# The routed experts' weights are rounded and split inside attention's last two pairs

### Which function is being tuned?

```python
def ffn(x, w_router, we1, we3, we2, ws1, ws3, ws2):
    xt = x.reshape(T, D)
    probs = softmax(xt @ w_router, axis=-1)
    top_w, top_i = top_k(probs, 4)
    top_w = top_w / sum(top_w, axis=-1, keepdims=True)
    cw = zeros((T, E)).at[arange(T)[:, None], top_i].add(top_w)
    g = silu(einsum('td,edh->teh', xt, we1)) * einsum('td,edh->teh', xt, we3)
    moe_out = einsum('teh,ehd->td', g * cw[:, :, None], we2)
    shared = silu(xt @ ws1) * (xt @ ws3) @ ws2
    return shared / 5 + moe_out * (4 / 5)

xn = layernorm(x)
x = x + attention(xn, ...) + ffn(xn, ...)
```

### What was edited?

The high parts of the routed weights get a place that is allocated ahead of attention's buffers and lies over those of attention that are not read any more when they are written; the first block of tokens for the shared expert (`xg`), which had been loaded there ahead of time, is now loaded in the feed-forward stage. ScalarE rounds one or two experts' weights behind the exponentials of given steps of pairs 30 and 31, VectorE splits four of them between the side maxima of pair 30 and the others in pair 31, and the loops at the begin of the feed-forward stage go. The places of a pair in `stack` move by one, so that those read last lie elsewhere. The loads of the raw weights are issued one pair earlier.

```diff
@@ -59,6 +59,9 @@
 BANK = [(m - WIDE_FROM) % 4 if WIDE_FROM <= m < WIDE_TO else m % 2 for m in range(NPART)]
 PROJECT_AT = 6
 NB = 3
+ROUND_AT = {(2, 3): (0,), (2, 4): (1,), (2, 5): (2,), (2, 6): (3,), (2, 7): (4, 5), (1, 0): (6,), (1, 1): (7, 8),
+            (1, 2): (9,), (1, 3): (10,), (1, 4): (11,), (1, 5): (12, 13), (1, 6): (14,), (1, 7): (15,)}
+SPLIT_AT = {14: 0, 17: 1, 20: 2, 23: 3}
 
 
 def wait(eng, sem, count):
...
@@ -101,8 +104,9 @@
         x_rows = x.rearrange("b (t p) d -> (b t) p d", p=P)
         out_tiles = out.rearrange("b (g t p) d -> (b g) p t d", p=P, t=GT)
 
-        with nc.sbuf_tensor("xg", [P, 2, 2, DC, GRP], F32R) as xg:
+        with nc.sbuf_tensor("we_hi", [P, NX, WCOL], F32R) as we_hi:
             pass
+        we_rounded, we_split = sem("we_rounded"), sem("we_split")
         with ExitStack() as early:
             v_all = early.enter_context(nc.sbuf_tensor("v_all", [P, T // P, D], F32))
 
...
@@ -606,12 +610,12 @@
                 q, k = h * DH, (2 + h) * DH
                 for src, row, place, at in ((qk_hi, q, Q[h], 0), (qk_lo, q, Q[h], DH), (qk_hi, q, Q[h], 2 * DH),
                                             (qk_hi, k, K[h], 0), (qk_hi, k, K[h], DH), (qk_lo, k, K[h], 2 * DH)):
-                    sp.dma_start(stack[at:at + DH, p, place, :].bitcast(F32),
+                    sp.dma_start(stack[at:at + DH, (p + 1) % NB, place, :].bitcast(F32),
                                  src[row:row + DH, :].bitcast(F32)).then_inc(stacked, 16)
 
         def place_max(n, p):
             sp.wait_ge(max_turned, n + 1)
-            sp.dma_start(stack[STK:STK + 1, p, 0:2, :].rearrange("r h s -> r (h s)").bitcast(F32),
+            sp.dma_start(stack[STK:STK + 1, (p + 1) % NB, 0:2, :].rearrange("r h s -> r (h s)").bitcast(F32),
                          max_row[:].bitcast(F32)).then_inc(max_placed, 16)
 
         def store(n, p):
...
@@ -675,20 +679,19 @@
             step(n, n % NB)
         n = TRIPS * NB + 1
         step(n, n % NB, weights=False)
-        step(n + 1, (n + 1) % NB, weights=False, saves=False)
-
+        stack_pair(NPAIR - 1, (NPAIR - 1) % NB)
         sp.wait_ge(tokens_saved, 16 * (T // P))
         load_late(0)
         load_late(1)
-        step(n + 2, (n + 2) % NB, stack_next=False, weights=False, saves=False)
+        step(n + 1, (n + 1) % NB, stack_next=False, weights=False, saves=False)
+        load_token(NPAIR - 1, (NPAIR - 1) % NB)
         load_late(2)
         load_late(3)
         load_late(4)
+        step(n + 2, (n + 2) % NB, stack_next=False, weights=False, saves=False)
         sp.dma_start(wo_late, late_weights[0].rearrange("(c p) n -> p c n", p=P)).then_inc(wo_loaded, 16)
         step(n + 3, (n + 3) % NB, stack_next=False, weights=False, place=False, saves=False)
 
-        sp.wait_ge(v_staged, NPAIR)
-        sp.dma_start(xg[:, 0].bitcast(F32), xT_dram[0]).then_inc(xg_loaded, 16)
         store(NPAIR - 1, (NPAIR - 1) % NB)
 
     @block.gpsimd
...
@@ -836,8 +839,8 @@
             q0 = c * P
             while q0 < S:
                 q1 = min((q0 // GRP + 1) * GRP, S)
-                last = nc.tensor.matmul(ps[:, q0:q1], stack[0:STK + 1, p, K[h], c * P:(c + 1) * P],
-                                        stack[0:STK + 1, p, Q[h], q0:q1], start=True, stop=True)
+                last = nc.tensor.matmul(ps[:, q0:q1], stack[0:STK + 1, (p + 1) % NB, K[h], c * P:(c + 1) * P],
+                                        stack[0:STK + 1, (p + 1) % NB, Q[h], q0:q1], start=True, stop=True)
                 q0 = q1
             last.then_inc(scored, 1)
 
...
@@ -936,10 +939,24 @@
             nc.scalar.activation(probs[:, s % NP, c * P:S], ps_s[h][:, c * P:S], ACT.Exp, scale=SCALE
                                  ).then_inc(exped, 1)
 
+        def round_late(e):
+            if e % WB == 0:
+                act.wait_ge(raw_loaded[e // WB], 16 * (2 * DC + 1))
+            if e == 0:
+                act.wait_ge(v_staged, NPAIR)
+                act.wait_ge(projected, 2 * NPAIR)
+                act.wait_ge(w_split, NPAIR)
+                act.wait_ge(stacked, 192 * NPAIR)
+            if e == 14:
+                act.wait_ge(scored, NSTEP * (NPAIR - 2))
+            nc.scalar.activation(we_hi[:, e], w_late[:, e], ACT.Copy).then_inc(we_rounded, 1)
+
         def step(n, projects=True):
             for c in range(QB):
                 for h in range(2):
                     exp(n, c, h)
+                for e in ROUND_AT.get((NPAIR - n, c), ()):
+                    round_late(e)
                 if projects and c == 1:
                     round_weights(n + 3)
             if projects:
...
@@ -1016,6 +1033,11 @@
             nc.vector.tensor_tensor(o_b[:], turned[:, :, 2 * DH:3 * DH],
                                     rlam[:].unsqueeze(2).broadcast_to([P, QB, DH]), ALU.mult).then_inc(ob_done, 1)
 
+        def split_late(e):
+            dve.wait_ge(we_rounded, e + 1)
+            nc.vector.tensor_tensor(w_late_lo[:, e], w_late[:, e], we_hi[:, e].bitcast(F32), ALU.subtract
+                                    ).then_inc(we_split, 1)
+
         def step(n, p, sides=True, projects=True, turns=True):
 
             if turns:
...
@@ -1023,8 +1045,13 @@
             if sides:
                 for m in range(NPART):
                     side_maxima(n + 1, (p + 1) % NB, m)
+                    if n == NPAIR - 2 and m in SPLIT_AT:
+                        split_late(SPLIT_AT[m])
                 join_maxima(n + 1, (p + 1) % NB)
                 negate_max(n + 1)
+            else:
+                for e in range(len(SPLIT_AT), E):
+                    split_late(e)
             copy_out(n)
             if projects:
                 low_part(n + 3, 0)
...
@@ -1064,14 +1091,14 @@
...
-                 xg, xg_loaded, o_free, ident, rms_eps, gate, rows, tile_expert, slots, slot_out, scattered, padded):
+                 w_hi, w_rounded, w_split, xg_loaded, o_free, ident, rms_eps, gate, rows, tile_expert, slots, slot_out, scattered, padded):
-    sb("xg_place", [P, 2, 2, DC, GRP], F32R)
-    w_hi = sb("we_hi", [P, NX, WCOL], F32R)
+    sb("we_hi_place", [P, NX, WCOL], F32R)
+    xg = sb("xg", [P, 2, 2, DC, GRP], F32R)
...
@@ -1171,7 +1198,7 @@
         load_residual(0)
         sp.wait_ge(x_loaded, 16)
         load_residual(1)
-        sp.wait_ge(xg_loaded, 16)
+        load_tokens(0)
         load_tokens(1)
         for i in range(NPR):
             if i + 4 < NPR:
...
@@ -1286,8 +1313,6 @@
                 if e == 2 and g + 1 < NG:
                     root(g + 1)
 
-        for e in range(E):
-            round_weights(e)
         round_slots(0)
         round_slots(1)
         silu_slots(0)
...
@@ -1419,8 +1444,6 @@
                     scale(g + 1)
                 low_part(g, e)
 
-        for e in range(E):
-            split_weights(e)
         split_slots(0)
         split_slots(1)
         middle_slots(0)
```

More of the change, by code:

```diff
@@ L120, in build @@
                 attention(nc, ctx, wqk, pair_weights, xT, xT_dram, v_all, ident, lam_sum, o_dram,
-                          (woT, we1, we3, we2, ws1, ws3, ws2), w_raw, wo_raw, raw_loaded, wo_loaded, xg, xg_loaded,
+                          (woT, we1, we3, we2, ws1, ws3, ws2), w_raw, w_lo, we_hi, wo_raw, raw_loaded, wo_loaded, we_rounded, we_split,
                           o_free, x_rows, mean_std, rows, slots, scattered,
@@ L125, in build @@
             feed_forward(nc, ctx, x_tiles, out_tiles, o_dram, xT_dram, w_raw, wo_raw, w_lo, wo_lo, raw_loaded,
-                         wo_loaded, xg, xg_loaded, o_free, ident, rms_eps, gate, rows, tile_expert, slots, slot_out,
+                         wo_loaded, we_hi, we_rounded, we_split, xg_loaded, o_free, ident, rms_eps, gate, rows, tile_expert, slots, slot_out,
                          scattered, padded)
@@ L519, in attention @@
 def attention(nc, ctx, wqk, pair_weights, xT, xT_dram, v_all, ident, lam_sum, o_dram,
-              late_weights, w_late, wo_late, raw_loaded, wo_loaded, xg, xg_loaded, o_free, x_rows, mean_std,
+              late_weights, w_late, w_late_lo, we_hi, wo_late, raw_loaded, wo_loaded, we_rounded, we_split, o_free, x_rows, mean_std,
               rows, slots, scattered, blank, padded):
@@ L814, in side @@
                 pe.wait_ge(side_max, NPART * n + before + 1)
-            last = nc.tensor.matmul(part_bank(n, m)[:, 0:k1 - k0], stack[0:STK, p, Q[h], i * P:(i + 1) * P],
-                                    stack[0:STK, p, K[h], k0:k1], start=True, stop=True)
+            last = nc.tensor.matmul(part_bank(n, m)[:, 0:k1 - k0], stack[0:STK, (p + 1) % NB, Q[h], i * P:(i + 1) * P],
+                                    stack[0:STK, (p + 1) % NB, K[h], k0:k1], start=True, stop=True)
             last.then_inc(side_scores, 1)
@@ L1107, in feed_forward @@
     ps_ys = lambda i: ps_y[:, (i % 2) * 2:(i % 2) * 2 + 2, :]
-    w_rounded, w_split, wo_rounded, wo_split = (sem(n) for n in ("we_rounded", "we_split", "wo_rounded", "wo_split"))
```

(1 more changed line is left out.)

### What did one profiled run look like?

The page is one execution under the profiler, slowest core; times in us unless marked ns, Lnnn a source line. Parts: engine busy times, 40 slices in busy tenths (PEclk is TensorE's granted clock), DMA queues, the critical chain, the costliest instruction groups (busy, mean ns, idle before and its releaser), DMA issues. The chain is left out here.

```text
span 1403.9 us, 22717 instructions
## 1 busy us (share of the span) xinstructions
PE 1256.4 (89%) x6756; PEld 808.4 (58%) x6756; DVE 879.1 (63%) x2312; ACT 612.0 (44%) x1061; POOL 534.7 (38%) x993
## 2 busy tenths in 40 slices
PE   5537999999999999999999999893899999999994
PEld 4424454454454454544544544441798999888884
DVE  7675666666666666666666666544455555478875
ACT  3203444444444444343444444345466566444441
POOL 0011444544544544534444444553000000277775
PEclk9857999999999999999999999986899999999997
DMA  7516335345344344354353353367354555346663
GB/s 224 208 26 158 87 98 134 86 106 128 88 112 119 91 112 115 95 120 103 98 124 99 95 134 84 110 211 232 113 169 155 188 175 173 122 160 226 219 230 102
DMA packets 155781, 190.55 MB, mean 136 GB/s; under 512 B 50192, under 2 KB 111120, under 8 KB 154640
## 3 DMA queue, kind: packets, MB, share of 16 engines
q1 hardware_dynamic: 142608, 153.44, 39.8%
q0 software_dynamic: 13056, 35.67, 7.8%
HBM read 73.43 MB, written 56.62 MB: 93 GB/s over the span
## 5 line engine op out<-in xcount | busy, mean ns | idle before, releaser
L936 ACT ACTIVATE probs<-ps_s 128x512 f32<-128x512 f32 (+7 forms) x512 | 308.8, 649 | 404.8 <-PE ps_s L839 367.1
L856 PE MATMUL ps_o<-probs,v_ones 128*64 128x512 f32 (+3 forms) x1536 | 333.9, 514 | 6.0 <-POOL probs L718 6.0
L985 DVE CUSTOM_DVE_ANT_0 masked_part<-ps_x,mask 128x384 bf16<-128x384 f32 (+2 forms) x442 | 219.1, 497 | 150.8 <-PE ps_x L815 142.2
L718 POOL TENSOR_SCALAR_AFFINE_SELECT probs<-probs 128x128 f32<-128x128 f32 x512 | 147.8, 293 | 405.5 <-ACT probs L936 400.2
L815 PE MATMUL ps_x<-stack 96*128 96x512 f32 (+1 forms) x632 | 239.3, 398 | 17.6 <-DVE o_b L1016 12.9
L815 PEld LDWEIGHTS ps_x<-stack 96*128 96x128 f32 x632 | 115.1, 190 | 233.2 <-DVE part_max L985 139.4
L1203 POOL DMA_INDIRECT picked<-slot_results,rows x128 | 133.3, 1041 | 297.4 <-DMA slot_results<-ys 254.4
L839 PE MATMUL ps_s<-stack 97*128 97x512 f32 (+3 forms) x768 | 237.2, 372 | 5.0 <-issue 2.2
L839 PEld LDWEIGHTS ps_s<-stack 97*128 97x128 f32 x768 | 132.3, 193 | 57.9 <-issue 20.9
L988 DVE TENSOR_REDUCE part_max<-ps_x 128x1 f32<-128x512 f32 x190 | 131.1, 690 | 51.1 <-PE ps_x L815 51.1
L747 POOL DMA_INDIRECT slot_tokens<-token,token_rows x128 | 129.5, 1012 | 49.2 <-issue 48.8
(11 more groups left out here) (192 smaller groups left out, 2131.9 us busy)
## 6 DMA issues: line engine op xcount, KB each, us to landing
stack<-qk_hi SPq DMA_DIRECT2D x256, 128.0 KB
xs<-slot_tokens SPq DMA_DIRECT2D x72, 256.0 KB, 2.9
slot_results<-ys SPq DMA_DIRECT2D x72, 256.0 KB, 2.0
stack<-qk_lo SPq DMA_DIRECT2D x128, 128.0 KB
xT<-turned SPq DMA_DIRECT2D x8, 1024.0 KB, 5.3
tokens_turned<-xT SPq DMA_DIRECT2D x32, 256.0 KB, 2.7
xg<-tokens_turned SPq DMA_DIRECT2D x8, 1024.0 KB, 7.1
x_in<-in_L_attn_x SPq DMA_DIRECT2D x8, 512.0 KB, 5.3
```

The lines of the kernel that those rows point to most:

```text
L718: pool.affine_select(out=probs[:, at, c * P:(c + 1) * P], in_=probs[:, at, c * P:(c + 1) * P], compare_op=ALU.is_ge, fill=0.0, base=0, pat ...
L856: last = nc.tensor.matmul(ps_o[h * 64:(h + 1) * 64, q0:q1], v_ones[:, p, c, :], probs[:, (2 * c + h) % NP, q0:q1], start=(c == 0), stop=(c ...
L936: nc.scalar.activation(probs[:, s % NP, c * P:S], ps_s[h][:, c * P:S], ACT.Exp, scale=SCALE).then_inc(exped, 1)
L985: nc.vector.tensor_tensor_reduce(masked_part[:, m % 4, 0:width], part, mask[:, GRP - width:GRP], 1.0, -3e38, ALU.add, ALU.max, out).then_i ...
```

### How fast was the old version?

| | us |
|---|---|
| median of 3 runs (1404.41 to 1407.04) | 1404.77 |
| profiled execution, its own time | 1405.63 |
| span of its profile | 1403.9 |
| TensorE busy in the span | 1256.4 |
| VectorE busy | 879.1 |
| ScalarE busy | 612.0 |
| GpSimd busy | 534.7 |

### What happened to the run time?

The edit hardly moved the run time (+0.32%).

The kernel after takes 1409.12 us against 1404.72 us of the kernel before in the same comparison (medians of 19 runs each): a ratio of 1.0032 (of the means, as all ratios below), with a 95% interval of 1.002 to 1.0044. It is slower by about 4.4 us. The span of its profiled execution is 1407.2 us (before 1403.9).

A forecast was written before the change was run, and what follows sets the result against it. The prediction took TensorE's reading of 24 words to bound the feed-forward's start, so 0 us gained there; attention's 0.3, 1.0 and 0.3 us sum to 1.6, and 1404.8 + 1.6 = 1406.4 us, range 1401.5 to 1410.5.

The forecast's parts named there:

- nothing is gained at the feed-forward's begin: Start of feed-forward: 14 us of splitting lie beside 15.4 us of word reads, so removing them gives 0 us.
- The cost in the last pair: Attention's last pair: roundings exceed ScalarE's gaps by about 0.9 us, but GpSimd sets the end; counted 0.3 us slower.
- The cost in the pair before: Attention's second-to-last pair: four splits of 0.87 us between side maxima, TensorE's loads already waiting for VectorE; 1.0 us slower.
- The earlier loads: Attention: weight loads now issued ahead of a row of maxima may hold it; 0.3 us slower.
- The way by which the time was to fall to 1398 us: Feed-forward start: words read faster once ScalarE and VectorE leave SBUF alone, up to 8 us saved; any faster time had 0.18.

### Why the forecast had the right direction and too small a size

**The main cause of the slower time** is that VectorE's splits, moved beside attention, hold up GpSimd, and GpSimd's cuts of the diagonal blocks hold up TensorE. In the last pair GpSimd's instructions became longer only where they overlap a split (a cut 0.409 us in the mean against 0.294, the scaling of a block of tokens 2.02 against 1.22), and that pair grew from 22.56 to 27.39 us. With the splits alone put back into the feed-forward stage, and the roundings and earlier loads left inside attention, the last pair took 22.01 us, the cuts 0.291, and the whole kernel 1405.95 us at a ratio to the original of 1.0001 (0.9988 to 1.0013), where the full change has 1.0032 (1.002 to 1.0044). Over all profiles the pair took 27.39 and 27.67 us in the two kernels with splits beside it, and 21.78 to 22.87 in the four without. Some 1.2 us of the growth stand in products at the lower level of TensorE's clock, which lasted 10.2 us at the pair's begin with the splits and 3.4 to 6.8 without.

**That nothing is gained at the feed-forward's begin was forecast, and holds.** The forecast read that the first expert product begins 3.45 us after VectorE had finished, and that TensorE's sequencer was reading 24 words with expert numbers until then, a chain that the change leaves alone. From the end of attention to the first product 22.80 us pass before the change, and 22.78 after. That the words are what holds it was shown by reading two of them first and the others between the pairs of tiles: the product then came 8.82 us behind attention's end in the changed kernel. The time fell by less (its ratio to the kernel before is 1.0004, with the full change 1.0032), since 10.35 of the 13.96 us gained were lost again among the routed pairs of tiles.
**The cost in the last pair was put at 0.3 us; it is 4.83.** This is the step that failed. The forecast compared ScalarE's gaps with the length of a rounding, and found room, rightly: with the roundings alone in the last pair it is not longer. It also saw that GpSimd's cuts, scatters and clears set that pair's end. But it gave the twelve splits of that pair no term at all. VectorE has the time for them (it is idle there from 939.4 to 958.2 us in the kernel before); what they share with the engine that sets the end was not asked. Splits and GpSimd both work in SBUF. The Trainium skill, on its page "SBUF — State Buffer", section "Who interferes with whom", says that a VectorE instruction with two inputs from SBUF contends with a GpSimd instruction that reads SBUF, and that `tensor_reduce` does not. This case's traces agree: with the splits put back and sixteen maxima of the same length (0.950 against 0.958 us) at their places, each reading one input and writing one column, the cuts stayed at 0.293 us and the last pair at 21.78. That it is the second input, and not the wider write, no run shows for the cuts. For a clear a row of the kernel before shows it: a subtraction with one input from PSUM, one from SBUF and 512 columns written left it at 0.96 us, where splits took one to 1.71.

**The range held by its width.** The sum was 1.6 us slower and 4.4 came; 1409.12 us lies inside 1401.5 to 1410.5 because the range is 9 us wide. A time slower by more than 0.2%, which is what came, had been given 0.32, against 0.50 for less than that.

**The cost in the pair before was put at 1.0 us, and 0.7 is read.** The kernel after is 0.21 us behind the kernel before at the last side product ahead of the first split (925.92 against 925.71), and 0.94 behind at the copy of the outputs. Most of it is VectorE's side maxima coming later, little the stretched cuts: with the one-input maxima at the places of the splits the same stretch lost 0.50 us (from 0.84 us ahead of the kernel before to 0.34), with nothing at these places 0.02. **The earlier loads were put at 0.3 us;** with them and the roundings in place and the splits back, no cost is resolved.

**The way by which the time was to fall to 1398 us did not come.** The words don't read faster with ScalarE and VectorE out of SBUF: 301 ns in the median and 15.1 us from the first to the last in both kernels.

**Where the rest lies.** At the first expert product the profiled run is 5.49 us later than before, at the end 3.3. From that product to the first of the shared expert it takes 227.92 us before and 225.46 after, so 2.46 us come back there. TensorE begins this stretch at the lower level of its clock, for 5.0 us before and 3.7 after, which is worth some 0.6 us (an estimate: half of the difference); the rest was not explained. Since the runs of the kernel after spread from 1405.1 to 1414.5 us, the medians decide.

### What carries over to other kernels?

An engine's idle time is not free to fill if the work shares something with the engine that sets the end: before moving an elementwise operation with two inputs from SBUF onto VectorE, look whether GpSimd is on the path there (here 4.8 us in one pair). Before work is moved off the begin of a stage, look for what else ends last there, register loads of the sequencer included; the chain of waits may name the runner-up, and the gap behind it tells. And when that limit is lifted, the next is near: with the words out of the way the first product came 14 us earlier, and 5 of them were lost at once to slot loads queued behind others.

### What did the runs show of the hardware?

- A VectorE subtraction with both inputs in SBUF (128 x 768, 0.95 us) stretches GpSimd instructions that overlap it: a cut from 0.29 us to 0.77 (begun at 927.83, beside a split of 927.39), the token's scaling from 1.22 to 2.02. At times it is the split that gets longer, and GpSimd does not (1.43 us against a median of 0.96, begun at 958.11, beside two cuts of 0.30 and 0.29). A maximum of the same length with one input and one column written does neither.
- GpSimd's indirect DMA is held up too: 1.71 us beside two splits against 0.96 for a clear, 1.50 against 0.98 for a scatter. The Trainium skill's page "SBUF — State Buffer", section "Who interferes with whom", infers that `tensor_tensor` leaves the making of descriptors alone. Here the measurement differs, for this indirect form: the cut behind the long clear begins at 943.06, right at its end. Which part of the instruction is held up no run shows.
- A load of a word from SBUF into a register of TensorE's sequencer takes 0.30 us and comes every 0.66 us (15.1 us for 23 steps), in order with the matmuls, with VectorE and ScalarE busy beside it (the kernel before) or for the most part idle (after).
